# A two-layer transformer block on one core: value products on column strips, cross attention on 64-wide tiles

### Which function is being tuned?

```python
# layer 0: attention and cross attention (v has 8 columns per head)
scores = jnp.where(causal, jnp.einsum('bhqd,bhkd->bhqk', q, k) / sqrt(8), -1e4) + alibi * m
attn = jnp.einsum('bhqk,bhkd->bhqd', softmax(scores), v)
...
attn = softmax(jnp.einsum('bkgsd,bktd->bkgst', qh, kh) / sqrt(8))     # 8 key heads, groups of 4
out = jnp.einsum('bkgst,bktd->bkgsd', attn, vh)
...
# layer 1: attention (v has 16 columns per head, 4 key heads for 16 query heads)
attended = jnp.einsum('bhts,bshd->bthd', softmax(scores), v)
...
# layer 1: latent cross attention, H=16, K=128, D_C=64, D_CQ=192, R=64
q_big = apply_rope(jnp.einsum('bshk,hkq->bshq', q_hk, w_kc_q), sin_q, cos_q)
kv_r = apply_rope(kv_c, sin_k, cos_k)
q_r = jnp.einsum('bshq,hqr->bhsr', q_big, W_qr)
k_r = jnp.einsum('bld,hdr->bhlr', kv_r, W_kr)
scores = jnp.einsum('bhsr,bhlr->bhsl', q_r, k_r)
ctx_c = jnp.einsum('bhsl,bld->bhsd', softmax(scores), kv_r)
```

### Which lines change?

- The value area becomes one 32-column tile per head (`vx`). Each value product has a stationary tile of 32 columns and writes 32 partitions of the bank, strip r, with no accumulation across strips. For the attentions with shared keys (layer 0 cross attention, layer 1 attention) the four products of a bank are issued together after the fourth exponential; PT holds four jobs instead of two.
- In the latent cross attention the heads go in pairs e = 0, 1 on partitions 0 to 63 and 64 to 127: the query projection (`keys`) writes column halves, the scores and transposed scores read row halves (the keys are there twice), each into its own bank. The steps `xs`, `xst` handle eight heads instead of four, and the value product is a step of its own (`xpv`).
- The negated maxima are split on VectorE into three bf16 parts, transposed in bf16, and added to the transposed scores by one bf16 matmul of 64 rows with a selection matrix.
- The layer-1 qkv weights get a place of their own and are loaded with the other constants.

```diff
 elif n >= 1: # value products of the small attentions, on PE
-    s.wait(pe, "st_exp", p, off["s"] + n + 1)
-    if a is L0:
+    if not a.shared:
+        s.wait(pe, "st_exp", p, off["s"] + n + 1)
         for r in range(4):
-            last = pe.matmul((PC, PD)[half][u][:, 128 * row:128 * row + 128], value_window(u, n, r),
-                             PT[u][:, n % 2, r, :], start=(r == 0), stop=(r == 3), skip_group_check=True)
-    else:
-        strip = row if a is X0 else n
-        group = half if a is X0 else (7 if n in (1, 2) else 0)
-        last = pe.matmul((PC, PD)[half if a is X0 else 0][u][:].rearrange("p (g t) -> p g t", g=4),
-                         value_window(u, group, strip), PT[u][:, n % 2], start=(strip == 0),
-                         stop=(strip == 3), skip_group_check=True)
-    last.then_inc(sg_["pv_ps"], 1)
+            last = pe.matmul((PC, PD)[half][u][32 * r:32 * r + 32, 128 * row:128 * row + 128], vx[u][:, 4 * n + r, :],
+                             PT[u][:, n % 4, r, :], start=True, stop=True, skip_group_check=True)
+        last.then_inc(sg_["pv_ps"], 1)
+    elif n % 4 == 3:
+        s.wait(pe, "st_exp", p, off["s"] + n + 1)
+        for r in range(4):
+            last = pe.matmul((PC, PD)[n // 4][u][32 * r:32 * r + 32, :].rearrange("p (g t) -> p g t", g=4),
+                             vx[u][:, n - 3 + r, :], PT[u][:, r], start=True, stop=True, skip_group_check=True)
+        last.then_inc(sg_["pv_ps"], 1)
...
 elif what == "keys":
-    for h in range(4):
+    for j in range(2):
         for k in range(2):
-            last = pe.matmul((PC, PD)[a % 2][u][0:C, 128 * h:128 * h + 128], wqk[:, k, 4 * a + h, :],
-                             rp[u][:, 2 * k, h, :], start=(k == 0), stop=(k == 1))
+            for e in range(2):
+                last = pe.matmul((PC, PD)[a % 2][u][64 * e:64 * e + 64, 128 * j:128 * j + 128],
+                                 wqk[:, k, 4 * a + 2 * j + e, :], rp[u][:, 2 * k, 2 * j + e, :], start=(k == 0),
+                                 stop=(k == 1), skip_group_check=True)
...
 elif what == "xs":
-    for h in range(4):
-        last = pe.matmul((PA, PB)[n % 2][u][:, 128 * h:128 * h + 128], qkT(u, n)[:, h, :], kvT[u][:],
-                         start=True, stop=True)
+    for j in range(4):
+        for e in range(2):
+            last = pe.matmul(((PA, PB), (PC, PD))[a][e][u][:, 128 * j:128 * j + 128], qkT[u][64 * e:64 * e + 64, 4 * a + j, :],
+                             kvT[u][64 * e:64 * e + 64, :], start=True, stop=True, skip_group_check=True)
 elif what == "xmax":
-    pe.transpose(PD[u][0:HX, 0:128], nmx[u][:, 0:HX], ident[:]).then_inc(sg_["nm_ps"], 1)
+    pe.transpose(PD[u][:, 0:64].bitcast(BF16), nm3[u][:].rearrange("p e x -> p (e x)"), identb[:]) \
+        .then_inc(sg_["nm_ps"], 1)
 elif what == "xst":
-    pe.matmul(dst[:].rearrange("p (g t) -> p g t", g=4), kvT[u][:], qkT(u, n),
-              start=True, stop=True, skip_group_check=True)
-    for h in range(4):
-        last = pe.matmul(dst[:, 128 * h:128 * h + 128], ident[0:HX, 4 * n + h:4 * n + h + 1].broadcast_to([HX, 128]), nmT[u][:],
-                         start=False, stop=True, skip_group_check=True)
+    for e in range(2):
+        pe.matmul(dst[e][u][:].rearrange("p (g t) -> p g t", g=4), kvT[u][64 * e:64 * e + 64, :],
+                  qkT[u][64 * e:64 * e + 64, 4 * a:4 * a + 4, :], start=True, stop=True, skip_group_check=True)
+    for j in range(4):
+        for e in range(2):
+            last = pe.matmul(dst[e][u][:, 128 * j:128 * j + 128],
+                             sel[64 * e:64 * e + 64, 4 * a + j:4 * a + j + 1].broadcast_to([64, 128]),
+                             nmT3[u][64 * e:64 * e + 64, :], start=False, stop=True, skip_group_check=True)
...
 elif what == "xmax": # VectorE, new
+    nm = nmx[u][:, 0:HX].rearrange("p (e j) -> p e j", e=2)
+    chain(dve.tensor_copy(nm3[u][:, :, 0:8], nm))
+    chain(dve.tensor_tensor(nrest[u][:], nm, nm3[u][:, :, 0:8], ALU.subtract))
+    chain(dve.tensor_copy(nm3[u][:, :, 8:16], nrest[u][:]))
+    chain(dve.tensor_tensor(nrest[u][:], nrest[u][:], nm3[u][:, :, 8:16], ALU.subtract))
+    dve.tensor_copy(nm3[u][:, :, 16:24], nrest[u][:]).then_inc(sg_["nm3"], 1)
...
 # the order of the steps behind the queries of the cross attention
-           *[("xs", n) for n in range(XJ)], ("xmax",), *[("xst", n) for n in range(XJ + 1)], ("xct", 0), ("xct", 1), ("xproj",), ("rnorm",),
+TAIL = [[("xs", 0)], [("xs", 1)], [("xmax",)], [("xst", 0)], [("xst", 1)], [("xpv", 0)], [("xpv", 1)], [("xpv", 2)], [("xpv", 3)],
+        [("xct", 0)], [("xct", 1)], [("xproj",)], [("rnorm",)], [("turn", 2)]]
```

More of the change, by code:

```diff
@@ L134 @@
            *[step for n in range(1, XJ) for step in (("big", n, 0), ("keys", n - 1), ("big", n, 1))], ("keys", XJ - 1)]
[L135 to L140, removed]
+TAIL = [[("xs", 0)], [("xs", 1)], [("xmax",)], [("xst", 0)], [("xst", 1)], [("xpv", 0)], [("xpv", 1)], [("xpv", 2)], [("xpv", 3)],
+        [("xct", 0)], [("xct", 1)], [("xproj",)], [("rnorm",)], [("turn", 2)]]
+for j in range(TOP0):
+    TAIL[j].append(GATHERS[j])
+    TAIL[j + 6].append(SUMS[j])
+B_STEPS = [("turn", 0), ("qkv", L1), *attention_steps(L1), ("out", 0), ("proj", 0), ("xnorm",), ("turn", 1), *QUERIES,
+           *[step for steps in TAIL for step in steps], ("prenorm",), ("logits",), ("choose",)]
 LENGTH_A = dict(turn=1.5, qkv=6, kq=2, s=1.0, q2=2, st=1.4, ov=0.7, ob=1.5, out=2, proj=2.5, norm=3.5, xout=2, rnorm=2.5, logits=1.5,
               choose=2, place=1, weigh=4, prenorm=1.5, scatter=0.1, gather=0.1, sum=0.3, xnorm=3, big=2.2, keys=2.5, xs=2,
-              xmax=1.5, xst=2.8, xct=1.5, xproj=3.5)
+              xmax=2.5, xst=1.6, xpv=1, xct=1.2, xproj=3.5)
 LENGTH_B = dict(LENGTH_A, kq=1, st=1.5)
@@ L250, in program @@
         neverT = sb("neverT", [128, 128])
+        nm3, nmT3, nrest = two("nm3", [128, 2, 64], BF16), two("nmT3", [128, 128], BF16), two("nrest", [128, 2, 8])
+        sel = sb("sel", [128, 8], BF16)
         stats, mv, var, rstd = two("stats", [128, 6]), two("mv", [128, 2]), two("var", [128, 1]), two("rstd", [128, 1])
@@ L270, in program @@
         wh, wl = sb("wh", [128, 2, KC, 256], F32R), sb("wl", [128, 2, KC, 256], F32R)
-        ye, yg0 = sb("ye", [128, GROUP, D]), sb("yg0", [128, 8, D])
-        arena2, arena3 = sb("arena2", [128, 3520]), sb("arena3", [128, 2624])
+        ye, yg = sb("ye", [128, GROUP, D]), two("yg", [128, 8, D])
         blocks1 = [k[:, 4:8, :].rearrange("p (h r) t -> p h (r t)", h=2) for k in kT]
[L274 to L288, removed]
+        vx = two("vx", [128, 32, 32])
         oT = [k[:, 1024:2048].rearrange("p (h g t) -> p h g t", h=2, g=4) for k in karea]
-        PT = two("PT", [128, 2, 4, 128])
+        PT = two("PT", [128, 4, 4, 128])
         rden = two("rden", [128, 32])
@@ L358, in program @@
         fv = [a[:, 896:1024].rearrange("p (u n) -> p u n", u=2) for _, a in staged]
-        kvr, kvT = two("kvr", [128, 128]), two("kvT", [C, 128])
+        kvr, kvT = two("kvr", [128, 2 * C + 1]), two("kvT", [128, 128])
         rp = [k[0:HQ, :].rearrange("p (k h t) -> p k h t", k=4, h=4) for k in karea]
[L361 to L368, removed]
+        qkT = [q[:].rearrange("p (h t) -> p h t", h=8) for q in qarea]
         cn = [k[:, 0:1024].rearrange("p (h c) -> p h c", c=C) for k in karea]
@@ L376, in program @@
         dw = sb("dw", [128, B, NF])
-        dwp = sb("dwp", [128, B, 3, NF], BF16)
-        dwT = sb("dwT", [3 * NF, B * 128], BF16)
-        spread = sb("spread", [3 * NF, 2, 128], BF16)
+        vflat = [v[:].rearrange("p h w -> p (h w)") for v in vx]
+        dwp = vflat[0][:, 512:512 + B * 3 * NF // 2].bitcast(BF16).rearrange("p (b a n) -> p b a n", b=B, a=3)
+        dwT = w_qkv1[0:3 * NF].rearrange("p c n -> p (c n)")[:, 0:512].bitcast(BF16)
+        spread = vflat[1][0:3 * NF, 512:640].bitcast(BF16).rearrange("p (v n) -> p v n", v=2)
         drest = eq[:].rearrange("p a e -> p (a e)")[:, 0:B * NF].rearrange("p (b n) -> p b n", b=B)
@@ L638, in attention @@
                     s[u].wait(act, "st_ps", p, off["s"] + n + 1)
-                    if n >= 2:
-                        s[u].wait(act, "pv_ps", p, off["s"] + n - 1)
-                    act.activation(PT[u][:, n % 2], (PA, PB)[n % 2][u][:].rearrange("p (g t) -> p g t", g=4), ACT.Exp,
+                    if n >= 4:
+                        s[u].wait(act, "pv_ps", p, off["pv"] + (1 if a.shared else n - 3))
+                    act.activation(PT[u][:, n % 4], (PA, PB)[n % 2][u][:].rearrange("p (g t) -> p g t", g=4), ACT.Exp,
                                    scale=a.scale).then_inc(sg_["st_exp"], 1)
                 elif what == "ov":
-                    s[u].wait(act, "pv_ps", p, off["s"] + 4 * n + 4)
+                    s[u].wait(act, "pv_ps", p, off["pv"] + (n + 1 if a.shared else 4 * n + 4))
                     copy(oT[u][:, n], (PC, PD)[n][u][:].rearrange("p (g t) -> p g t", g=4)).then_inc(sg_["ov_sb"], 1)
@@ L706, in step_b @@
```

(98 more changed lines are left out.)

49 lines of the change are left out of this document (18 added, 31 removed).

### Where does the old version spend its time?

One profiled execution on the slowest core, in us unless ns is written; L12 is line 12 of the kernel. 1 busy time (PEld: TensorE's weight loads), 2 busy tenths in 40 slices (PEclk: granted clock), 3 DMA queues, 4 the chain that ended last, 5 costly groups with the idle time before them and its releaser, 6 DMA issues.

```text
span 1584.8 us, 19990 instructions
## 1 busy us (share of the span) xinstructions
PE 1345.6 (85%) x7010; PEld 1030.8 (65%) x7010; DVE 663.3 (42%) x1761; ACT 407.2 (26%) x792; POOL 250.1 (16%) x310
## 2 busy tenths in 40 slices
PE   6978788778778499538889899989988996999998
PEld 3566466466466298526776776678667865777776
DVE  5034544544544355344444544444453223333333
ACT  2444434434344122112112211221121112111111
POOL 0000220220220400122330233032312100000000
PEclk9999889889898699859887988798798767999999
DMA  6620000000010289600000000000100000111111
GB/s 208 215 76 1 27 27 0 26 26 0 25 48 25 77 320 371 233 27 1 28 27 1 3 23 26 0 10 17 26 0 1 1 1 14 39 41 41 41 39 50
DMA packets 50241, 85.61 MB, mean 54 GB/s; under 512 B 9812, under 2 KB 28397, under 8 KB 50201
## 3 DMA queue, kind: packets, MB, share of 16 engines
q1 hardware_dynamic: 44057, 69.31, 13.0%
q0 software_dynamic: 6144, 15.77, 3.3%
HBM read 59.85 MB, written 26.22 MB: 54 GB/s over the span
## 4 chain that ended last, share of the span: by engine, by line
PE 65%; DVE 12%; issue 9%; POOL 6%; DMA 3%; ACT 3%; SPq 2%; DVEq 0%; POOLq 0%; ACTq 0%
PE bank L1090 9%; PE bank L1111 6%; PE bank L1014 4%; PE bank L846 4%; PE bank L841 4%; PE bank L767 3%; PE bank L1001 3%; POOL karea L605 3%; PE bank L946 3%; PE bank L1025 2%; PE bank L1042 2%; DVE nmx L1161 2%; PE bank L1039 2%; PE bank L801 2%; PE bank L783 2%
## 5 line engine op out<-in xcount | busy, mean ns | idle before, releaser
L1161 DVE TENSOR_REDUCE nmx<-bank 128x4 f32<-128x512 f32 x160 | 107.8, 687 | 85.6 <-PE bank L801 83.9
L1014 PE MATMUL bank<-xnT,wqc 128*96 128x128 f32 x1024 | 138.1, 295 | 0.0
L1014 PEld LDWEIGHTS bank<-xnT,wqc 128*96 128x96 f32 x1024 | 130.2, 180 | 7.3 <-issue 5.6
L641 ACT ACTIVATE PT<-bank 128x512 f32<-128x512 f32 x160 | 95.5, 597 | 148.6 <-PE bank L827 79.5
L605 POOL TENSOR_TENSOR karea<-karea 96x512 f32<-96x512 f32 x64 | 81.4, 1290 | 262.9 <-DVE karea L1348 262.9
L846 PE MATMUL bank<-PT,arena 128*128 128x512 f32 x192 | 102.7, 623 | 4.7 <-ACT PT L641 4.7
L1470 DVE TENSOR_TENSOR karea<-karea,bank 128x512 f32<-128x512 f32 x50 | 34.4, 688 | 167.7 <-PE bank L1090 167.7
L543 POOL TENSOR_TENSOR var<-mv,eps 128x1 f32<-128x1 f32 x48 | 9.2, 191 | 595.3 <-DVE mv L1144 595.2
L1111 PE MATMUL bank<-ye,karea 128*128 128x256 f32 x400 | 99.4, 392 | 0.0
L1348 DVE TENSOR_TENSOR karea<-bank,cosq 96x512 f32<-96x512 f32 x64 | 43.9, 686 | 116.6 <-PE bank L1001 56.6
L1001 PE MATMUL bank<-karea,wqk 96*64 96x128 f32 x512 | 71.9, 300 | 22.6 <-POOL karea L605 22.2
(11 more groups left out here) (256 smaller groups left out, 2505.4 us busy)
## 6 DMA issues: line engine op xcount, KB each, us to landing
area<-in_w_e SPq DMA_DIRECT2D x40, 320.0 KB, 4.7
xrows<-zrow SPq DMA_DIRECT2D x8, 1024.0 KB, 11.3
area<-in_w_gu SPq DMA_DIRECT2D x25, 256.0 KB, 2.6
yg<-xrows SPq DMA_DIRECT2D x8, 512.0 KB, 5.3
arena<-xrows SPq DMA_DIRECT2D x8, 512.0 KB, 5.5
yrows<-ye SPq DMA_DIRECT2D x8, 512.0 KB, 5.1
yrows<-area SPq DMA_DIRECT2D x8, 512.0 KB, 4.9
ye<-in_w_d SPq DMA_DIRECT2D x25, 128.0 KB
```

Of the source, the lines that this page charges most:

```text
L641: act.activation(PT[u][:, n % 2], (PA, PB)[n % 2][u][:].rearrange("p (g t) -> p g t", g=4), ACT.Exp, scale=a.scale).then_inc(sg_["st_exp"], 1)
L1014: last = pe.matmul((PA, PB)[half][u][0:HQ, 128 * h:128 * h + 128], wqc[:, c, lo:lo + HQ], xnT[u][:, c, :], start=(c == 0), stop=(c == KC - 1))
L1161: dve.tensor_reduce(nmx[u][:, 4 * n:4 * n + 4], (PA, PB)[n % 2][u][:].rearrange("p (g t) -> p g t", g=4), AX.X, ALU.max, negate=True).then ...
```

### What were the times without the change?

| | before |
|---|---|
| device time, median of 3 | 1588.81 us (1587.61 to 1597.16) |
| profiled execution: own time / span | 1586.6 us / 1584.8 us |
| busy PE / PE weight load | 1345.6 us (85%) / 1030.8 us (65%) |
| busy DVE / ACT / POOL | 663.3 (42%) / 407.2 (26%) / 250.1 us (16%) |
| mean granted clock of TensorE | 0.876 of full speed |
| chain that ended last | PE 65%, DVE 12%, issue 9%, POOL 6%, DMA 3%, ACT 3% |

### Did it help?

New time over old: 0.9607, so faster.

The changed kernel takes 1528.83 us (median of 4 runs, 1527.87 to 1533.47) against 1592.38 us (1587.61 to 1597.16) of the kernel before in the same comparison: a ratio of 0.9607 (95% interval 0.9566 to 0.9648), faster by some 63 us. The prediction was 1,484 us.

A forecast was written before the change was run, and what follows sets the result against it. TensorE was taken to bound both stages. Of 213 us of matmul time saved, 35 + 85 = 120 us would get through, less some 15 us for clock and split: 105 us, giving 1,484 us, between 1,425 and 1,545.

The forecast's parts named there:

- The matmul time saved: Stages A and B: five matmul groups at half their time save 171 us, the addition of the maxima 42; 213 us together.
- How much gets through: Half of stage A's 70 us and 60% of stage B's 143 us shorten the kernel: 35 + 85 = 120 us.
- GpSimd's additions: Stage B: the query projection already waits 22.2 us for GpSimd, a reason to let only 60% of 143 us through.
- The clock: TensorE gets a lower clock where it idles more; some 15 us lost, together with the split of the maxima.
- 15 us were set aside: Some 15 us taken off the 120 us gain, for a lower TensorE clock and the split of the maxima together.
- The larger fear: Stages A and B: idling TensorE gets 1.2 GHz for much of them, ending near 1,620 us; slower given 0.09.
- The split of the maxima: Splitting the maxima costs time, counted with the lower clock in some 15 us.
- their shares: The gain expected to reach the end: 35 us from stage A, 85 us from stage B.

### Why was the prediction right in direction and too far in size?

The main cause of the measured outcome, 1528.8 us against 1592.4: matmuls on separate strips and halves of the array run side by side, and TensorE's busy time fell by 174 us, from 1,346 to 1,172. Some 58 us of that reached the end of the profiled execution, 63 us by the medians. In stage A (the attentions of layer 0) the clock fell and TensorE idles 18 us more; in stage B (the attention and latent cross attention of layer 1) it idles 95 us more, most of it waiting for VectorE and GpSimd.

- **The matmul time saved: right in mechanism, a little low by groups, too high as time of the engine.** Priced at half, five groups (value products, query projection, scores and transposed scores of the latent cross attention) were to save 171 us and the addition of the maxima 42. They saved 185 us (342.4 to 157.2) and 43.9 us. The products with 512 columns on four strips fell from 102.7 to 29.6 us, beyond half; those with 128 columns from 72.1 to 29.3; the pairs of halves to 0.50 to 0.63 of their time. The value product of the latent cross attention, not in the sum and on the same tiles as before, fell by another 14 us; why was not tested. But matmuls of different groups had overlapped, 36 us of it in stage A, so that the engine's busy time fell by 172 us in the two stages and not by 243. The Trainium skill, "TensorE: Matmul & The Clock Gate", Part 3, gives 2.38 times for three column tiles of 512 columns; the 3.5 times measured here on four strips in float32 agrees with its order.
- **How much gets through: this step failed.** Half of stage A's saving and 60% of stage B's, 35 and 85 us, were to reach the end; 21.7 and 37.1 us did. In stage A that is 23% of the 93.5 us that the groups lost, and 54% of the 40.1 us that the engine lost: there the share was near and the time it was applied to too large. In stage B it is 25% of 149.8 us, or 28% of 132.2 us, and this miss of 48 us is the largest. The idle share before the change was read as what the engine could still lose; but an engine that idles 13% of a stage (9% in the stretch that was read), behind two streams that wait on other engines, was already not what alone set the stage's length. With GpSimd's additions cut short the stage B of the kernel before got 47.6 us shorter, with every matmul left in.
- **The clock: foreseen, mis-sized.** 15 us were set aside for it and for the split of the maxima together. In stage A TensorE's idle share rose from 22 to 27%, the granted clock fell from 0.86 to 0.79, a mean of more time at 1.2 GHz, and the unchanged groups took 17 us longer. That this was a cost is shown in the profile: with three idle-filling matmuls ahead of each wait for the queries the clock was 0.87, the stage's other groups took 35 us less, and the stage 9.1 us less, extra work included, though the whole kernel gained nothing (1528.4 us). The larger fear, that the clock turns the gain into a loss, did not come true: in stage B it stood at 0.81 against 0.82.
- **The split of the maxima: mis-sized.** Five chained operations on VectorE stand between the last maximum and the first transposed score. With one operation instead of five the kernel took 1505.9 us, 20 to 23 us less; with the maxima back in float32 1513.3 us, 10 to 15 us less than the whole change, though the matmuls of that step grew from 6.7 to 18.5 us. In this kernel the split costs more than its matmul time is worth. Part of its price comes from GpSimd: two of the five operations took 716 and 750 ns on average, up to 1.26 us where they ran beside GpSimd's additions, and 210 and 175 ns with the additions cut short. The prediction did not count with GpSimd there.
- **GpSimd's additions: seen, but misread.** The 22.2 us of TensorE's wait for them were the reason given for letting only 60% through. Cutting the additions from 512 to 32 elements made the kernel before 46.6 us faster (41 by the ratio), and the changed one 59.5 us. So they lay on the chain through each stream before the change. TensorE's wait rose by 47.5 us with the change, but only some 14 us of the change's gain went there; most of that wait is old delay that matmul time used to cover.

The two stages fell short of their shares by 13 and 48 us. The 15 us set aside made up for a part of that, and the time lies 45 us above the forecast.

Of the 95 us by which TensorE's idle time in stage B grew, the split (20 to 25 us) and the additions (14 us, in part the same stretch) are isolated. The rest, among it 13 us more ahead of the first transposes of the layer-1 attention, was not, and neither the new order of the steps nor the strips and halves were undone by themselves.

### What carries over to other kernels?

Where two streams share an engine in one fixed order of steps, price a saving on that engine by what the stage does when another engine on the chain is made faster or slower, not by the busy share: here 91% busy paid out a quarter. Add up the engine's busy time and not that of its groups, as groups overlap: 93.5 us by groups were 40.1 us of the engine. Don't buy matmul time with chained small operations on another engine when TensorE waits for their result, and look at what runs beside them: here two of the five took three to four times as long on average where GpSimd's additions were not cut short. And count with the clock: matmul time taken out leaves idle time, and the work that stays may run slower.

### What did the runs show of the hardware?

Small VectorE operations were stretched several times over while GpSimd's additions ran. Two of the five operations that split the maxima, on 16 elements a row, meet the additions in every second turn of the changed kernel (start in us, duration in us, engine and line):

```profile
900.23 2.47 POOL L578 TENSOR_TENSOR karea<-karea 96x512 f32<-96x512 f32 x2 [7.19 <-DVE karea L1311]
900.26 1.26 DVE L1385 TENSOR_TENSOR nrest<-nmx,nm 128x16 f32<-128x16 f32 x1
901.55 1.18 DVE L1386 CAST nm<-nrest 128x16 bf16<-128x16 f32 x1
```

Both, and a normalization, over stage B (busy us, mean ns):

```profile
L1386 DVE CAST nm<-nrest 128x16 bf16<-128x16 f32 x8 | 6.0, 750 | 0.3
...
L1385 DVE TENSOR_TENSOR nrest<-nmx,nm 128x16 f32<-128x16 f32 x8 | 5.7, 716 | 0.3
L1400 DVE TENSOR_SCALAR xn<-x,mv,rstd 128x256 f32 x6 | 5.3, 882 | 5.8 <-POOL rstd L517 5.8
```

The same lines with the additions cut short:

```profile
L1400 DVE TENSOR_SCALAR xn<-x,mv,rstd 128x256 f32 x6 | 2.5, 413 | 5.8 <-POOL rstd L517 5.8
...
L1385 DVE TENSOR_TENSOR nrest<-nmx,nm 128x16 f32<-128x16 f32 x8 | 1.7, 210 | 0.3
...
L1386 DVE CAST nm<-nrest 128x16 bf16<-128x16 f32 x8 | 1.4, 175 | 0.3
```

The maxima of the layer-1 attention, which VectorE reads from PSUM, took 684 ns on average in both kernels, though 8 of the 32 ran beside an addition in the first. VectorE's busy time in stage B fell by 26 us with the additions cut short, in the kernel before by 6 us. The Trainium skill, "Advanced Engine Details and Errata", section "VectorE Performance Modes", says that the second Vector port is shared with GpSimd, so that GpSimd instructions and VectorE instructions in a two-port mode block each other. The trace agrees in that operations beside the additions waited (882 against 413 ns on average for the normalization); which of them ran in such a mode no run shows. So a chain of tiny operations pays more where GpSimd works on SBUF at the same time, as it does here in every second turn: there the rotation that starts GpSimd's additions is the operation right ahead of the split.
